# Node 0's projections by query block beside the causal attention, and eight weight fusions in the node stage

**Profile.** How to read it: one execution, slowest core, us unless ns; L and a number is a source line. 1 busy time by engine, 2 the same in 40 slices (tenths; PEclk the granted TensorE clock), 3 DMA queues, 4 the chain that set the end, 5 groups by cost and what they waited for, 6 DMA issues and landing times.

```text
span 4413.3 us, 64686 instructions; the slowest of 8 cores (4345.9 to 4413.3 us)
## 1 busy us (share of the span) xinstructions
PE 3969.3 (90%) x20449; PEld 1593.0 (36%) x20846; DVE 1790.7 (41%) x3146; ACT 1914.9 (43%) x1975; POOL 41.7 (1%) x82
## 2 busy tenths in 40 slices
PE   3888899789999899999999999999999999998884
PEld 1333344333333333333433333343333333433331
DVE  2444455323443432343344234423443344335566
ACT  1345300154444264444444444444444444456661
POOL 0000000000000000000000000000000000000000
PEclk9899999989999999999999999999999999999997
DMA  9666787656555456565555655465645554443331
GB/s 164 138 144 148 152 208 145 148 150 199 174 158 205 143 167 201 167 200 182 200 164 171 207 184 190 158 204 185 198 155 198 164 181 154 171 144 139 125 120 58
DMA packets 148267, 735.27 MB, mean 167 GB/s; under 512 B 12554, under 2 KB 62474, under 8 KB 111794
## 3 DMA queue, kind: packets, MB, share of 16 engines
q1 hardware_dynamic: 137810, 600.41, 39.6%
q0 software_dynamic: 10144, 130.70, 15.8%
HBM read 702.37 MB, written 163.58 MB: 196 GB/s over the span
## 4 chain that ended last, share of the span: by engine, by line
PE 79%; DMA 9%; DVE 6%; issue 5%; ACT 1%; DVEq 0%; another core or an unknown queue 0%; POOL 0%; SPq 0%; ACTq 0%; POOLq 0%
PE psR L609 45%; PE psS L748 13%; PE psC L763 13%; DMA KV<-vh 5%; PE psM L773 5%; DMA KV<-kh 1%; PE psR L617 1%; DVE ctxf L1031 1%; DVE QH L813 1%; DVE NB L931 1%; PE psS L670 1%; DMA Wr<-attn_wqT 1%; DMA fus<-ST 1%; PE psC L684 1%; DVE ST L964 0%
## 5 line engine op out<-in xcount | busy, mean ns | idle before, releaser
L1107 ACT ACTIVATE Pb<-psS,negC 128x1024 bf16<-128x1024 f32 x1536 | 1682.1, 1112 | 1743.4 <-PE psS L748 1739.8
L763 PE MATMUL psC<-Pb,KV 128*128 128x512 bf16 x3006 | 911.0, 383 | 64.6 <-DMA KV<-vh 29.4
L748 PE MATMUL psS<-QH,KV 128*128 128x512 bf16 x2991 | 911.3, 385 | 52.6 <-DMA KV<-kh 32.4
L763 PEld LDWEIGHTS psC<-Pb,KV 128*128 128x128 bf16 x3072 | 297.9, 99 | 447.2 <-issue 108.4
L748 PEld LDWEIGHTS psS<-QH,KV 128*128 128x128 bf16 x3072 | 266.5, 99 | 430.4 <-issue 190.2
L609 PE MATMUL psR<-ctxn,Wr 128*128 128x512 bf16 x1495 | 370.7, 390 | 8.2 <-DVE ctxn L1035 5.2
L609 PE MATMUL psR<-SRC,Wr 128*128 128x512 bf16 x1500 | 361.3, 385 | 10.0 <-DMA SRC<-x1b 3.6
L609 PE MATMUL psR<-NB,Wr 128*128 128x512 bf16 x1491 | 357.0, 382 | 6.8 <-issue 1.4
L609 PE MATMUL psR<-qE,Wr 128*128 128x512 bf16 x1493 | 353.4, 380 | 6.2 <-issue 1.8
L773 PE MATMUL psM<-Pb,sel_sb 128*32 128x512 bf16 x3072 | 307.8, 391 | 0.0
L998 DVE CAST ST<-psR 128x512 bf16<-128x512 f32 x192 | 132.7, 692 | 424.1 <-PE psR L609 424.1
(11 more groups left out here) (139 smaller groups left out, 2467.6 us busy)
## 6 DMA issues: line engine op xcount, KB each, us to landing
Wr<-cvt SPq DMA_DIRECT2D x68, 2048.0 KB, 9.2
KV<-kh SPq DMA_DIRECT2D x192, 512.0 KB, 5.0
KV<-vh SPq DMA_DIRECT2D x192, 512.0 KB, 5.7
Wr<-fus SPq DMA_DIRECT2D x36, 2048.0 KB, 8.7
kh<-ST SPq DMA_DIRECT2D x24, 1024.0 KB, 15.4
vh<-ST SPq DMA_DIRECT2D x24, 1024.0 KB, 11.1
qR<-qsp SPq DMA_DIRECT2D x24, 1024.0 KB, 11.8
qsp<-qE SPq DMA_DIRECT2D x22, 1024.0 KB, 10.1
```

The costliest lines, as they stand in the source:

```text
L748: mm = te.matmul(out=psS[:, (i % 2) * 1024 + h * 512:(i % 2) * 1024 + h * 512 + 512], lhsT=Kr[U % 2][:, kt * 128:(kt + 1) * 128], rhs=qh4[ ...
L763: mm = te.matmul(out=psC, lhsT=Vr[U % 2][:, kt, :], rhs=Pf[:, i % 4, h * 512:(h + 1) * 512], start=(kt == 0), stop=(kt == 15))
L1107: ac.activation(out=Pf[:, i % 4, :], in_=psS[:, (i % 2) * 1024:(i % 2) * 1024 + 1024], func=AF.Exp, bias=negC[:, 4 + s, u:u + 1], scale=1. ...
```

**Timings so far.**

- median of 3 runs: 4393.23 us (4386.31 to 4404.49)
- profiled execution, its own time: 4414.35 us
- its span, slowest core: 4413.3 us (cores 4345.9 to 4413.3)
- granted TensorE clock, mean per core: 0.965 to 0.972
- TensorE busy: 3969.3 us (90%), 20449 matmuls
- ScalarE busy: 1914.9 us (43%)
- VectorE busy: 1790.7 us (41%)
- DMA: 735.27 MB, mean 167 GB/s
- chain that ended last: TensorE 79%, DMA 9%, VectorE 6%, issue 5%

**Computes.**

```
x = layernorm(x + causal_attention(x))                 # 2 latent heads of 32, 8 query heads
nodes = {-1: x}
for c in range(6):
    q = ew[c,0] * (nodes[in_q] @ We[eq] + be[eq])      # in_q = c-1
    k = ew[c,1] * (nodes[in_k] @ We[ek] + be[ek])
    v = ew[c,2] * (nodes[in_v] @ We[ev] + be[ev])
    o = softmax((q @ Wq[c]) (k @ Wk[c])^T / sqrt(128)) (v @ Wv[c]) @ Wo[c]     # 8 heads, not causal
    nodes[c] = act_w[c] * o + q
x = layernorm(x + layernorm(nodes[5]))
```

**Change tried.**

- Node 0's projections are split by query block (`first_groups`): block 0's edge, key and value projections run beside causal block 2, its query projection and block 1's edge, key and value projections beside causal block 3, and the rest behind it. Each of node 0's weights is loaded once, and for this its three projections and the edge weight use the four slots.
- One fusion stays beside causal block 1. The other eight go into slots 0 and 2 of nodes 0 to 3, where their raw weights use the three slots of `Wr`.
- The causal attention's raw x is loaded to `SRC`, and the residual x of all four blocks to one float32 buffer, `ctxf`, where it was two in turn. Its store as float32 goes by SyncE's queue, not GpSimd's.
- The norms of projected heads (`kn`, `qn`), which need VectorE's squares, are put one matrix group later (`norms_later`), and the short chains that bound the scores (`neg_chain`) are woven between groups.
- The arithmetic is unchanged; `Dn3` and `Dsq3` are the buffers of the causal stage's statistics.

```diff
@@ -117,20 +117,12 @@
             + spare + [((nk, c, qb, 1), 2)])
 
 
-def first_node():
-    out = []
-    for hp in range(2):
-        blks = (2 * hp, 2 * hp + 1)
-        for b in blks:
-            out += [(("e0", b, m), 8) for m in range(CH)] + [(("qst", 0, b), 0)]
-        for b in blks:
-            out += heads_pass("kh", 0, b, []) + [(("stk", 0, b), 0)]
-        for b in blks:
-            out += [(("vh", 0, b, t, ns), 8) for t in range(4) for ns in range(2)] + [(("stv", 0, b), 0)]
-        for b in blks:
-            out += heads_pass("qh", 0, b, [])
-        out += [(("cvt", hp), 0)]
-    return out + [(("km", 0), 1)] + neg_chain(4, 4)
+def first_groups(b):
+
+    e0 = [(("e0", b, m), 8) for m in range(CH)] + [(("qst", 0, b), 0)]
+    kh = heads_pass("kh", 0, b, []) + [(("stk", 0, b), 0)]
+    vh = [(("vh", 0, b, t, ns), 8) for t in range(4) for ns in range(2)] + [(("stv", 0, b), 0)]
+    return e0, kh, vh, heads_pass("qh", 0, b, [])
 
 
 def finish(s):
@@ -144,16 +136,16 @@
 def slot_fill(c, qb):
 
     s = 4 * c + qb
-    before = s not in (0, 4)
     pc, pq = divmod(s - 1, 4)
-    out = []
+    late = neg_chain(4 + 4 * c + 2, 2) if qb == 1 and c else []
     if c == 5:
         tot, rec, hl, bc = finish(s - 1)
-        out += tot + GAP + rec + GAP + hl + GAP + weave(bc, GAP * 4)
-        out += [(("wo", pc, pq, m), 8) for m in range(CH)]
+        out = tot + GAP + rec + GAP + hl + GAP + weave(bc, GAP * 4)
+        wo = [(("wo", pc, pq, m), 8) for m in range(CH)]
+        out += wo[:1] + weave(late, wo[1:])
         if pc == 4:
             out += GAP + [(("qe", 5, pq, m), 8) for m in range(CH)] + [(("qst", 5, pq), 0)] + GAP
-            out += heads_pass("qh", 5, pq, GAP) + neg_chain(4 + 4 * 5 + 2, 2)
+            out += heads_pass("qh", 5, pq, GAP)
         else:
             out += last_norms(pq)
         return out
@@ -163,25 +155,27 @@
     kh = kh[:-1]
     vh = [(("vh", n, qb, t, ns), 8) for t in range(4) for ns in range(2)] if n >= 2 else []
     stk, stv = [(("stk", n, qb), 0)], [(("stv", n, qb), 0)] if n >= 2 else []
+    fuse = prep(1 + 2 * c + qb // 2) if c < 4 and qb in (0, 2) else []
     cvt = []
     if qb and 3 * c + qb + 3 < len(CONVERTED):
         cvt = [(("cvt", 3 * c + qb + 3), 0)]
+    if s == 0:
+        return ([(("cvt", 2), 0)] + kh[:2] + weave(neg_chain(6, 2), kh[2:]) + kn1 + stk + fuse[:9] + [(("cvt", 3), 0)] + fuse[9:])
+    if s == 4:
+        return kh + kn1 + stk + fuse + vh + stv
+    tot, rec, hl, bc = finish(s - 1)
     ready = [(("km", n), 1)] + neg_chain(4 + 4 * n, 2) if qb == 3 else []
-    late = neg_chain(4 + 4 * c + 2, 2) if qb == 0 and c >= 1 else []
-    if not before:
-        if s == 0:
-            return [(("cvt", 2), 0)] + kh[:5] + [(("cvt", 3), 0)] + kh[5:] + kn1 + stk
-        return late + kh + vh[:1] + kn1 + stk + vh[1:] + stv
-    tot, rec, hl, bc = finish(s - 1)
     wo = [(("wo", pc, pq, m), 8) for m in range(CH)] + ([(("nst", pc, pq), 0)] if pc <= 2 else [])
     q = pc + 1
     qe = [(("qe", q, pq, m), 8) for m in range(CH)] + [(("qst", q, pq), 0)]
-    out += tot + kh[:1] + rec + kh[1:2] + hl + kh[2:3] + bc[:2] + kh[3:6]
+    out = tot + kh[:1] + rec + kh[1:2] + hl + kh[2:3] + bc[:2] + kh[3:6]
     if n >= 2:
-        out += weave(bc[2:], kh[6:]) + kn1 + stk + cvt + wo + ready + vh[:3] + qe + vh[3:] + stv + heads_pass("qh", q, pq, []) + late
+        out += weave(bc[2:], kh[6:]) + kn1 + stk + fuse + cvt + wo[:2] + weave(ready + late, wo[2:])
+        out += vh[:3] + qe + vh[3:] + stv + heads_pass("qh", q, pq, [])
     else:
         vq = [(("vh", 1, pq, t, ns), 8) for t in range(4) for ns in range(2)] + [(("stv", 1, pq), 0)]
-        out += weave(bc[2:], kh[6:7]) + cvt + wo + kh[7:] + qe + kn1 + stk + ready + vq + heads_pass("qh", q, pq, [])
+        out += weave(bc[2:], kh[6:]) + kn1 + stk + fuse + cvt + wo + qe
+        out += weave(ready, vq[:7]) + vq[7:] + heads_pass("qh", q, pq, [])
     return out
 
 
@@ -220,17 +214,35 @@
     return steps
 
 
+def norms_later(seq):
+
+    out, held = [], []
+    for e in seq:
+        if e[0] in ("kn", "qn"):
+            held += [e] if e[3] == 1 else []
+            continue
+        out.append(e)
+        if e[0] in ("kh", "qh") and e[3] == 4:
+            out.append(("kn" if e[0] == "kh" else "qn", e[1], e[2], 0))
+        if held and e[0] in ("kh", "qh", "vh", "wo", "qe", "e0", "pr", "tot"):
+            out += held
+            held = []
+    return out + held
+
+
 def work_order():
     seq = [("wql", kc) for kc in range(CH)] + [("wol", g, ns) for g in range(2) for ns in range(2)]
     seq += [e for e, _ in x_projections(0)]
-    todo = list(range(9))
-    for qb, count in enumerate((1, 2, 2, 2)):
-        chain = (after_causal(qb - 1) if qb else []) + (x_projections(qb + 1) if qb < 3 else [])
-        preps = [e for f in todo[:count] for e in prep(f)]
-        todo = todo[count:]
-        seq += interleave(causal_steps(qb), weave(preps, chain))
-    seq += [e for e, _ in weave([e for f in todo for e in prep(f)], after_causal(3))]
-    seq += [e for e, _ in first_node()]
+    seq += interleave(causal_steps(0), x_projections(1))
+    seq += interleave(causal_steps(1), weave(prep(0), after_causal(0) + x_projections(2)))
+    e0, k0, v0, q0 = first_groups(0)
+    e1, k1, v1, q1 = first_groups(1)
+    e2, k2, v2, q2 = first_groups(2)
+    e3, k3, v3, q3 = first_groups(3)
+    seq += interleave(causal_steps(2), weave(e0 + k0 + v0, after_causal(1) + x_projections(3)))
+    seq += interleave(causal_steps(3), weave(q0 + e1 + k1 + v1, after_causal(2)))
+    tail = weave(e2 + k2 + v2, after_causal(3)) + [(("cvt", 0), 0)] + q1 + e3 + k3 + v3 + [(("cvt", 1), 0)] + q2
+    seq += [e for e, _ in tail + [(("km", 0), 1)] + weave(neg_chain(4, 2), q3)]
     for s in range(24):
         c, qb = divmod(s, 4)
         seq += interleave(slot_steps(s), slot_fill(c, qb))
@@ -238,7 +250,7 @@
             seq += [e for e, _ in bridge()]
     tot, rec, hl, bc = finish(23)
     seq += [e for e, _ in tot + rec + hl + bc + [(("wo", 5, 3, m), 8) for m in range(CH)] + last_norms(3)]
-    return [e for e in seq if e[0] != "gap"]
+    return norms_later([e for e in seq if e[0] != "gap"])
 
 
 def weights_of(e):
@@ -251,9 +263,9 @@
     if kind == "pb":
         return [("pb", e[1])]
     if kind == "e0":
-        return [("e0", e[1] // 2)]
+        return [("e0",)]
     if kind in ("qh", "kh", "vh") and e[1] == 0:
-        return [(kind, 0, e[2] // 2)]
+        return [(kind, 0)]
     if kind in ("qh", "kh", "vh", "wo", "qe"):
         return [(kind, e[1], e[2])]
     return []
...
@@ -320,9 +332,9 @@
                 first.setdefault(key, pos)
                 last[key] = pos
         self.weight = {}
-        holder, loads, turn = {}, {}, {4: 0, 3: 0}
+        holder, loads, turn = {}, {}, {4: 3, 3: 0}
         for key in sorted(first, key=lambda k: (first[k], k[0] == "pb")):
-            many = 4 if key[0] in ("wql", "wol", "pa", "pb") else 3
+            many = 4 if key[0] in ("wql", "wol", "e0") or key[-1] == 0 and len(key) == 2 else 3
             slot = turn[many] % many
             turn[many] += 1
             insert(last[holder[slot]] if slot in holder else None, ("ldw", key))
@@ -351,10 +363,10 @@
             loads[slot] += 1
             self.src[key] = (slot, loads[slot])
             node = -1 if key[0] == "e0" else NODES[key[1]][2 if key[0] == "kh" else 4]
-            made = base.index(("x1o", 3) if node < 0 else ("nst", node, key[2]))
-            freed = lasts[holder[slot]] if slot in holder else -1
+            made = base.index(("x1o", key[-1]) if node < 0 else ("nst", node, key[2]))
+            freed = lasts[holder[slot]] if slot in holder else base.index(("vl", 2 + slot))
             insert(max(made, freed), ("lds", key))
-            self.src_free[key] = base[freed] if slot in holder else None
+            self.src_free[key] = base[freed]
             holder[slot] = key
 
 
@@ -371,7 +383,7 @@
             insert(pos, ("ldq",) + divmod(s, 4))
 
         for qb in range(4):
-            insert(base.index(("x1o", qb - 2) if qb >= 2 else ("neg", qb, 1)), ("ldx", qb))
+            insert(base.index(("x1o", qb - 1) if qb else ("neg", 0, 1)), ("ldx", qb))
             insert(base.index(("vl", qb - 2)) if qb >= 2 else None, ("ldb", qb))
 
         base, after = later(base, after)
...
@@ -575,7 +591,8 @@
         tri = QH[:, 15872:16384].rearrange("p (r t) -> p r t", r=4)
         Pc = Pb.rearrange("p (s r t) -> p s r t", s=2, r=4)
         Pf = Pb.rearrange("p (s t) -> p s t", s=4)
-        xb3 = [blk(qR), blk(ctxn)]
+        xb3 = src3
+        Dn3, Dsq3 = [blk(qR), NB3], [blk(ctxn), qE3]
         lnS = sums
 
         def bank(e):
@@ -589,7 +606,7 @@
             return U // 8, U % 8
 
         def norm_input(L):
-            return ctxf if L in (1, 3) else lnx
+            return ctxf if L < 4 else lnx
 
         def key_tiles(qb):
             return 4 * qb + 4
@@ -693,7 +710,7 @@
```

(70 more changed lines are left out.)

**After the run.** Change in run time: +1.5%.

The changed kernel takes 4464.56 us (median, 4458.09 to 4472.78), the one before 4398.86 us in the same job: a ratio of 1.0152, 95% interval 1.0118 to 1.0187. It is slower, against the forecast. In some executions of this program the cores of one die run at a lower granted clock and take some per cent longer; all times here are of executions without that.

What follows compares the result with a forecast made beforehand. TensorE was taken to bound the node stage, with idle left between dependent steps in the causal stage. Gains of 95 us against 55 us of costs gave -40 us, 4353, rounded to 4350 us, range 4295 to 4400.

Steps and rivals of the forecast that it cites:

- Idle leaves with the work: Eight fusions moved from causal to node stage: 16% idle where they leave against 3% where they arrive, about 20 us saved.
- the better clock: The same eight fusions leave at a clock near 0.95 and come back near 1.00: 10 us saved.
- Waits for squares: Delayed norm groups save most of the 40.8 us in which TensorE waited for squares, about 35 us.
- The woven bound chains: Chains that bound the scores, woven between groups, save 10 of 28.1 us of TensorE's waits.
- First K loads: Node 0's weights load once and the first K loads meet less traffic: 20 of 32.4 us saved.
- The seam: Behind the causal stage, block 3's residual load waits for block 2's store in the one buffer: 30 us cost.
- Raw weights: Fusions' raw weights share three slots: 2 us in each of eight slots, 5 to 10 more in the first, about 25.
- The way to the other side: Raw weights 12 us late in each of eight slots, 96 us, ending about 4425; slower by over 0.5% had 0.10.

**Why the prediction was wrong.**

**The main cause.** The kernel became slower because data that one stage stores and the next reads back came late, and the sum had no term for it. The largest such wait stands behind the causal stage, where the reordering had taken away the work that used to lie between store and load: TensorE waits 39.8 us (median core) for node 0's source, x stored as bfloat16 and loaded again, at a granted clock of 0.89. With the norm chains of two blocks finished eight matrix groups earlier this wait is gone and the stretch 41 us shorter; so the part ahead of the first slot is 240 us shorter than before in place of 197, more than the 225 us that eight fusions cost in the node stage. Next come waits for V, whose store or load shares the DMA engines with the fusions' raw weights and the conversions: 27.9 us in slot 0, where it replaces one of 21 us for K, and 13.4 us in slot 4, where there was none. With the norm chains of two blocks earlier and the four conversions moved beside the causal stage the kernel took 47.5 us less by the median core, of 53.7 lost; part of that is slot 0's old wait, which went as well, and jobs differ by up to some 10 us. Some 11 us of the loss lie in the odd slots.

**"Idle leaves with the work" (30 us, with the better clock): half of it, and hidden.** The prediction gave each moved group the difference between 16% idle in the causal stage and 3% in the node stage. TensorE's idle time ahead of slot 0 rose from 158 to 192 us; with the wait for x gone it was 154, still about what it was before with 128 more groups. So the idle did not leave with the work: it belongs to the steps of the attention and to the transfers. What was won there, 240 against 225 us, is 15 us, not 30. (The eight fusions were put at 200 us; each adds 28.1 us to a full slot.) Nor did the clock give the 10 us in it: ahead of slot 0 it fell from 0.945 to 0.898, and was 0.919 with the wait for x gone. That matmul time in that part lies over other limits was seen with seven of eight matmuls taken out of eight fusions while their loads and stores stayed: 191 us of matmuls less gained 89 us (one execution), the clock in a causal block fell from 0.94 to 0.75, and two fusions behind the causal stage were worth 5.5 us.

**Waits for squares (35 us): the mechanism right, the worth wrong.** They fell from 40.7 to 2.2 us. Putting the norm groups back into the changed kernel brought 47 us of them back and cost 11.3 us of time, as 20 us of waits for V went at the same time. So these waits weren't worth their sum; what took up the remaining 16 us was not shown. The woven bound chains (10 us) took 16 of 28.1 us of waits away; what that was worth in time was not tested.

**First K loads (20 us): the sign of the sum wrong.** Waits for K fell from 21.1 to 8.3 us, those for V rose from 24.0 to 88.5. In slot 0 the wait grew from 21 to 28 us. The prediction counted as a gain the traffic that the change takes away (node 0's weights loaded once). What the change puts there, raw weights of the first fusion beside the conversions, it counted only as lateness of these weights, not as a delay of K and V. The Trainium skill, "DMA: Bandwidth & Descriptors", section "SWDGE vs HWDGE vs iDMA", says that GpSimd's and SyncE's transfers use different internal queues of the same DMA engines, which serve them in turn. The traces agree as far as they show it: V's store, on SyncE's queue, took 69.0 us beside four transfers of GpSimd's, and 19.8 us beside one, with the conversions moved away.

**The seam (30 us against): the right place, another wait.** The prediction looked at the residual's one buffer, whose load waits for a store. On the slowest core that load came while TensorE already waited for node 0's source, and VectorE waited 1.4 us for it. The wait that ended last was that for the source, x as bfloat16 stored and read back, for which the sum had nothing, and there were two of them, one for block 2 and one for block 3: the second is a store of 12.8 and a load of 20.9 us that no work covered. Some 14 us of the waits are a conversion beside that load: with the conversions moved away the load took 6 us, and the two waits fell from 39.8 to 25.6. The stretch became 41 us shorter with both waits gone. The clock had dropped too: TensorE's granted clock between the causal stage and slot 0 was 0.973 before, 0.894 after, and 0.980 with the waits gone. The Trainium skill, "TensorE: Matmul & The Clock Gate", section "What's actually happening", has the slower of two clocks as the default that activity lifts; the trace agrees in that it fell where TensorE stood still and came back where it didn't.

**Raw weights (25 us against): the wrong victim.** The prediction had TensorE wait for the raw weights of the fusions themselves. It didn't, in any slot. They delayed what went by the other queue, V's store and loads. With the raw loads cut to an eighth, slots 0 and 4 took 27.8 and 15.5 us less, but slots 1 to 3 took 18 us more, and the kernel 21.8 us less in all.

The sum had 95 us of gains; the runs show 15 us for the moved work and 11.3 us for the norm groups, and K's 20 us turned into V's loss. Against it stood 55 us of costs, of which the runs show none by the forecast's own way: the seam alone took 41, by another wait. The way to the other side that was named, raw weights late in each of eight slots, wasn't the one that was taken.

**What stays open.** Small waits for V, 4 to 7 us, come in each odd slot from 5 to 17 of the changed kernel, 39 us together where it was 16 before, and the granted clock of those slots is 0.98. Neither thin raw loads (40 us) nor early conversions (38) move them, and putting the norm groups back takes 0.2 to 2.6 us from each (29). They were not isolated.

**What to carry to other kernels.**

Before work is moved, ask what it stood in front of: a filler may cover a store and its reload, and taking it away uncovers them. For each value that is stored and read back, count the work left between store and use, at landing times under the traffic of the new place, not of the old. And a wait that is removed is worth only as much as the next limit lets through, so test its removal before its total goes into a sum.

**What the runs showed of the hardware.**

- A store of 1 MB on SyncE's queue, in runs of 1 KB, landed after 7.8 us (median of two) with none of GpSimd's transfers beside it (kernel before), 19.8 us beside one that converts from 4 MB of float32, 27.6 us beside one such and one of an eighth, 29.9 to 36.0 us beside two on six cores, and 69.0 us on the core where two more followed before it had landed.
- A load of 1 MB of bfloat16 (node 0's source, block 3) took 12.6 to 20.9 us with a conversion issued just ahead of it, and 5.9 to 6.7 us without.
- An issue of SyncE's that takes 0.32 us as a rule took 6.87 us behind four transfers issued in the 15 us ahead of it (a weight of 2 MB among them), 3.56 us in the same place of the kernel before, and up to 9.6 us elsewhere (10.0 before); the loads behind it in the same order start that much later.
- Lighter TensorE work went with a lower granted clock: with seven eighths of eight fusions' matmuls out, the median of the cores' means fell from 0.968 to 0.948, and that of one causal block from 0.94 to 0.75.
